# Query and key parts through a DRAM scratch instead of direct copies into the matmul stack

## The edit

For each batch row the six parts are stored once to a DRAM scratch (`spill`), one store of 256 KB for a part. A pair of units (eight heads) is then loaded from there with five loads: three parts and two parts for each of q and k, and one load that brings the last q part and the last k part. The part index of k runs backwards so that the parts a load needs lie together. The columns of the q and k weights and biases are permuted on the host, so that the 16 partitions of a unit's head dimension are strided in the scratch and both units of a pair lie together; rope's access patterns follow. The bias rows come straight from DRAM on ScalarE's queue, as does the rope table; ScalarE makes the high part. Some GpSimd memsets move behind the first layer norm. `parts` may be overwritten as soon as the old row's stores are done. TURNS is a new order.

The diff, cut to its core (of TURNS the first lines; memsets, declarations and waits that only follow new names are left out):

```diff
--- before.py
+++ after.py
@@ the steps in order @@
 TURNS = """
-bias ln_stats*2 ln_apply weights ln_apply xt weights*2 proj.0.0.0.01 xt weights proj.0.0.0.2 weights
-proj.0.0.0.3 proj.0.0.1.0123 proj.0.1.0.0 weights proj.0.1.0.123 proj.0.1.1.0123 qkt*2 mid*2 qkt*2 mid
-proj.0.0.3.0 mid ln_stats*2 proj.0.0.3.123 proj.0.1.2.0123 proj.0.1.3.01 proj.0.0.2.0 stack.0.0 stack.0.1
...
+ln_stats*2 weights*6 ln_apply*2 xt*2 proj.0.1.0.0 ln_stats*2 ln_apply*2 proj.0.0.1.01 bias proj.0.0.1.2
+proj.0.1.0.12 bias proj.0.0.0.0 proj.0.1.0.3 proj.0.0.1.3 proj.0.0.0.123 experts proj.0.1.1.0123 proj.0.0.2.0123
+qkt*2 proj.0.0.3.0 mid proj.0.0.3.123 mid qkt*2 spill.0.1.0 mid spill.0.0.0 proj.0.1.2.012 proj.0.1.3.0
+proj.0.1.2.3 proj.0.1.3.1 spill.0.0.1 mid spill.0.1.1 spill.0.0.2 xt proj.0.1.3.23 gate_a proj.1.0.0.0 ln_stats
+proj.1.0.0.12 xt ln_stats spill.0.1.2 weights*2 proj.1.0.0.3 proj.1.1.0.01 seed proj.1.1.0.23 proj.1.0.3.01
+proj.1.0.2.0 stack.0.0 row stack.0.3 row rmax*2 proj.1.0.3.2 seed stack.0.1 proj.1.0.3.3 proj.1.0.1.0 row
+proj.1.0.2.1 seed row rmax*2 seed proj.1.0.1.1 row rmax proj.1.0.2.23 row rmax proj.1.0.1.2 seed row*2 ln_apply
+msplit rmax*2 proj.1.0.1.3 seed*2 qkt row rmax proj.1.1.1.01 mt row rmax ln_apply seed proj.1.1.1.2 mid row rmax
+proj.1.1.1.3 row rmax seed tt*2 qkt xt qkt mid stack.0.2 row rmax row rmax tt*2 qkt spill.1.1.0 seed
...
-        w_raw = stack[:, :, :, :].rearrange("p a h s -> p (a h s)").bitcast(F32)
+        spill = [nc.dram_tensor(f"spill{b}", (6, P // 2, 2, 4 * S), BF16, kind="Internal").ap()
+                 for b in range(NB)]
+        w_raw = stack[:, :, :, :, :].rearrange("p g a h s -> p (g a h s)").bitcast(F32)
...
         expert_raw = ctx_n[:, 0, :]
-        BC = 4 * E // P
-        bias_raw, bias_hi, bias_lo = o_t[:, 0, 0:BC], o_t[:, 0, BC:2 * BC], o_t[:, 0, 2 * BC:3 * BC]
+        bias_raw = o_t[:, 0:4, :].rearrange("p (c u) s -> p c (u s)", c=2)
+        bias_hi = o_t[:, 4:6, :].rearrange("p u s -> p (u s)")
...
+        def part_of(w, i, t):
+            return parts[:, (i, 5 - i)[w], :, t * P:(t + 1) * P]
...
                 sp.dma_start(raw, source[:, k:k + 2, :]).then_inc(w_in[i], 16)
-                if i == 1:
-                    sp.wait_ge(bias_split, 1)
-                    sp.wait_ge(bias_zeroed, 1)
-                    for row, part in enumerate((bias_hi, bias_lo)):
-                        sp.dma_start(bias_rows[row:row + 97:32, 0:E].rearrange("c (p j) -> c p j", j=BC).bitcast(F32),
-                                     part).then_inc(bias_rows_in, 16)
+                if i == NWQ - 1:
                     sp.dma_start(v_bias[:, :], bias[0:1, 2 * E:3 * E].broadcast_to([P, E])).then_inc(v_bias_in, 16)
-                    sp.dma_start(rope_t[:, :, :, :], rope.rearrange("(t p) a d -> p t a d", p=P)).then_inc(rope_in, 16)
...
                 kind = step[0]
+                if kind == "spill":
+                    _, b, w, i = step
+                    sp.wait_ge((qh_ready, mid_ready, parts_ready)[i], 4 * b + 3 + w)
+                    sp.dma_start(spill[b][(i, 5 - i)[w], :, :, :], parts[:, (i, 5 - i)[w], :, :].rearrange("p g s -> p (g s)")
+                                 ).then_inc(spilled[w], 16)
                 if kind == "stack":
-                    _, b, u = step
-                    sp.wait_ge(parts_ready, 4 * (b + 1))
+                    _, b, g = step
+                    for w in range(2):
+                        sp.wait_ge(spilled[w], 48 * (b + 1))
                     if b:
-                        sp.wait_ge(t_full, 3 * (NU * (b - 1) + u + 1))
-                    for slot, (qp, kp) in enumerate(((0, 0), (0, 1), (0, 2), (1, 0), (1, 1), (2, 0))):
-                        sp.dma_start(stack[D * slot:D * (slot + 1), :, 4 * u:4 * u + 4, :],
-                                     parts[D * u:D * (u + 1), qp:4 + kp:3 + kp - qp, :, :]).then_inc(stack_in[u], 16)
+                        sp.wait_ge(t_full, 3 * (NU * (b - 1) + 2 * g + 2))
+                    kept = spill[b].rearrange("a (d g) u n -> a d g (u n)", g=NG)[:, :, g, :]
+                    for p0, terms in ((0, 3), (48, 2)):
+                        for w, part in ((0, 0), (1, 6 - terms)):
+                            sp.dma_start(stack[p0:p0 + D * terms, g, w, :, :].rearrange("p h s -> p (h s)"),
+                                         kept[part:part + terms, :, :]).then_inc(pair_in[g], 16)
+                    sp.dma_start(stack[80:96, g, :, :, :].rearrange("p a h s -> p a (h s)"),
+                                 kept[0:6:5, :, :].rearrange("a d n -> d a n")).then_inc(pair_in[g], 16)
...
                     rest = part_rest[:, r % 2, :].rearrange("p (g n) -> p g n", g=4)
-                    pw = parts[:, 3 * w:3 * w + 3, :, t * P:(t + 1) * P]
                     pool.wait_ge(mid_ready, r + 1)
-                    pool.tensor_tensor(pw[:, 2, :, :], rest, pw[:, 1, :, :], ALU.subtract).then_inc(parts_ready, 1)
+                    pool.tensor_tensor(part_of(w, 2, t), rest, part_of(w, 1, t), ALU.subtract).then_inc(parts_ready, 1)
...
         def _(act):
-            act.dma_start(bias_raw, bias.rearrange("o (p j) -> (o p) j", p=P)).then_inc(bias_in, 16)
+            act.wait_ge(bias_zeroed, 1)
+            for c, row in ((0, 0), (0, 1), (1, 1)):
+                act.dma_start(bias_raw[row:row + 97:32, c, :], bias.rearrange("o (r e) -> (o r) e", e=E)).then_inc(bias_in, 16)
+            act.dma_start(rope_t[:, :, :, :], rope.rearrange("(t p) a d -> p t a d", p=P)).then_inc(rope_in, 16)
...
                 kind = step[0]
+                if step == ("bias", 0):
+                    act.wait_ge(bias_in, 48)
+                    nc.scalar.activation(bias_hi.bitcast(F32R), bias_raw[:, 0, :], ACT.Copy).then_inc(bias_hi_done, 1)
...
                     wait_misc_full(act, step)
-                    if b and nth[step] % 4 == 0:
-                        for u in range(NU):
-                            act.wait_ge(stack_in[u], 96 * b)
-                    nc.scalar.activation(parts[:, 3 * w, :, t * P:(t + 1) * P],
+                    if b and t == 0:
+                        act.wait_ge(spilled[w], 48 * b)
+                    nc.scalar.activation(part_of(w, 0, t),
...
                     wait_misc_read(act, ("qkt", b, t, w))
-                    nc.scalar.activation(parts[:, 3 * w + 1, :, t * P:(t + 1) * P],
+                    nc.scalar.activation(part_of(w, 1, t),
...
+            dve.memset(bias_raw, 0.0).then_inc(bias_zeroed, 1)
...
             link(last)
-            dve.memset(bias_rows[:, :].bitcast(F32), 0.0).then_inc(bias_zeroed, 1)
...
                 kind = step[0]
-                if kind == "bias":
-                    dve.wait_ge(bias_in, 16)
-                    link(dve.tensor_copy(bias_hi.bitcast(F32R), bias_raw))
-                    dve.tensor_tensor(bias_lo.bitcast(F32R), bias_raw, bias_hi, ALU.subtract).then_inc(bias_split, 1)
+                if step == ("bias", 1):
+                    dve.wait_ge(bias_hi_done, 1)
+                    dve.tensor_tensor(bias_rows[:, :], bias_raw[:, 1, :], bias_hi, ALU.subtract).then_inc(bias_split, 1)
...
                         dve.wait_ge(rope_done, r - 1)
-                    q = misc(step)[:, :].rearrange("p (h d) -> p h d", d=D)
-                    dve.tensor_tensor(qk_rot[:, t, w, :].rearrange("p (h d) -> p h d", d=D), q,
-                                      cos_t[:, t:t + 1, :].broadcast_to([P, H, D]), ALU.mult)
+                    cos = cos_t[:, t, :].unsqueeze(1).unsqueeze(3).broadcast_to([P, 4, D, NU])
+                    sin = sin_t[:, t, :].rearrange("p (a d) -> p a d", a=2).unsqueeze(1).unsqueeze(4)
+                    dve.tensor_tensor(qk_rot[:, t, w, :].rearrange("p (g d u) -> p g d u", g=4, u=NU),
+                                      misc(step)[:, :].rearrange("p (g d u) -> p g d u", g=4, u=NU), cos, ALU.mult)
                     dve.tensor_tensor(
-                        rope_sin_part[:, r % 2, :].rearrange("p (h a d) -> p h a d", a=2, d=HALF),
-                        misc(step)[:, :].rearrange("p (h a d) -> p h a d", a=2, d=HALF)[:, :, ::-1, :],
-                        sin_t[:, t, :].rearrange("p (a d) -> p a d", a=2).unsqueeze(1).broadcast_to([P, H, 2, HALF]),
-                        ALU.mult).then_inc(misc_freed(step), 1)
+                        rope_sin_part[:, r % 2, :].rearrange("p (g a d u) -> p g a d u", g=4, a=2, u=NU),
+                        misc(step)[:, :].rearrange("p (g a d u) -> p g a d u", g=4, a=2, u=NU)[:, :, ::-1, :, :],
+                        sin.broadcast_to([P, 4, 2, HALF, NU]), ALU.mult).then_inc(misc_freed(step), 1)
...
                     b, u = U // NU, U % NU
-                    pe.wait_ge(stack_in[u], 96 * (b + 1))
+                    pe.wait_ge(pair_in[u // 2], 80 * (b + 1))
...
                         last = pe.matmul(row_bank[n % 2][:, h * P:(h + 1) * P],
-                                         stack[0:96, 0, 4 * u + h, t * P:(t + 1) * P],
```

(75 more changed lines are left out.)

21 lines of the change are left out of this document (5 added, 16 removed).

## The program it belongs to

```
xn = layernorm(x)                                  # x: 4 x 256 x 512, f32
q, k, v = split(xn @ qkv_w + qkv_b)                # 32 heads of 16
q, k = rope(q), rope(k)                            # halves of a head turned by cos and sin of the position
scores = (q @ k^T) / sqrt(16) + (1 - causal) * -66504
s = (softmax(scores) @ v) @ out_w + out_b
gates = softmax over the top 2 of 4 of (xn @ router_w^T)
g = silu(sum over e of gates[e] * ((xn @ A[e]^T) @ B[e]^T) * 4)
out = x + s * g
```

## Baseline

| | |
|---|---|
| time, median of 2 runs | 230.82 us (230.7 to 230.94) |
| time of the profiled execution | 230.81 us |
| its span | 229.0 us |
| TensorE (PE) busy | 206.1 us, 90% |
| weight loads (PEld) busy | 163.7 us, 71% |
| VectorE (DVE) busy | 162.4 us, 71% |
| ScalarE (ACT) busy | 140.7 us, 61% |
| GpSimd (POOL) busy | 125.7 us, 55% |
| granted TensorE clock | 1.00 in all stretches read |
| DMA | 22.30 MB, 97 GB/s on average |

### One profiled run, no edit

The page is one execution under the profiler, slowest core; times in us unless marked ns, Lnnn a source line. Parts: engine busy times, 40 slices in busy tenths (PEclk is TensorE's granted clock), DMA queues, the critical chain, the costliest instruction groups (busy, mean ns, idle before and its releaser), DMA issues.

```text
span 229.0 us, 5609 instructions
## 1 busy us (share of the span) xinstructions
PE 206.1 (90%) x1920; PEld 163.7 (71%) x1920; DVE 162.4 (71%) x364; ACT 140.7 (61%) x278; POOL 125.7 (55%) x237
## 2 busy tenths in 40 slices
PE   7689789989779899999899999779989989899993
PEld 7458688767667677679697878578877758677672
DVE  6675477998956698796748788667768669962552
ACT  2461532545858767676965785658777777867520
POOL 7209981467739564754655563719743644656401
PEclk9999999999999999999999999999999999999999
DMA  6899105545520455555025556520454555301102
GB/s 194 243 403 332 64 16 103 106 87 103 106 43 3 83 98 100 97 96 94 3 53 90 98 91 137 93 52 0 82 135 88 103 121 105 81 3 48 50 0 92
DMA packets 15817, 22.30 MB, mean 97 GB/s; under 512 B 5166, under 2 KB 5422, under 8 KB 15790
## 3 DMA queue, kind: packets, MB, share of 16 engines
q1 hardware_dynamic: 14686, 21.62, 42.0%
q10 hardware_dynamic: 1104, 0.34, 0.6%
HBM read 7.00 MB, written 2.10 MB: 40 GB/s over the span
## 4 chain that ended last, share of the span: by engine, by line
SPq 47%; PE 22%; DMA 10%; POOL 8%; ACT 5%; issue 5%; DVE 2%; DVEq 0%; ACTq 0%
SPq L345 45%; DMA stack<-parts 5%; PE o_bank L885 4%; POOL parts L419 3%; DMA stack<-in_w_all 3%; PE t_bank L861 3%; POOL w_lo L405 2%; POOL qk_rot L410 2%; PE misc_bank L761 2%; PE misc_bank L762 2%; PE misc_bank L763 2%; ACT parts L478 2%; PE row_bank L834 2%; ACT parts L486 2%; PE misc_bank L802 1%
## 5 line engine op out<-in xcount | busy, mean ns | idle before, releaser
L671 DVE TENSOR_REDUCE mx<-row_bank 128x4 f32<-128x512 f32 x96 | 63.8, 685 | 15.0 <-PE row_bank L834 14.6
L439 POOL TENSOR_SCALAR_AFFINE_SELECT probs<-probs 128x256 f32<-128x256 f32 (+1 forms) x96 | 45.4, 486 | 40.3 <-ACT probs L526 38.4
L526 ACT ACTIVATE probs<-t_bank 128x512 f32<-128x512 f32 x96 | 52.9, 596 | 13.6 <-PE t_bank L861 13.4
L515 ACT ACTIVATE row_bank<-row_seed 128x512 f32<-128x512 bf16 x64 | 38.0, 602 | 20.4 <-DVE mx L671 19.3
L804 PE MATMUL misc_bank<-w_lo,x_hi 128*128 128x512 f32 (+2 forms) x128 | 44.0, 355 | 0.0
L805 PE MATMUL misc_bank<-w_hi,x_lo 128*128 128x512 f32 (+2 forms) x128 | 42.6, 344 | 0.0
L834 PE MATMUL row_bank<-stack 96*128 96x128 bf16 x384 | 34.0, 220 | 7.2 <-DMA stack<-parts 5.3
L834 PEld LDWEIGHTS row_bank<-stack 96*128 96x128 bf16 x384 | 24.1, 97 | 15.0 <-DMA stack<-parts 8.4
L802 PE MATMUL misc_bank<-w_hi,x_hi 128*128 128x512 f32 (+2 forms) x128 | 31.3, 362 | 3.5 <-ACT x_hi L469 1.9
L861 PE MATMUL t_bank<-stack 99*128 99x256 bf16 (+1 forms) x256 | 31.5, 247 | 0.7 <-ACT probs L526 0.6
L410 POOL TENSOR_TENSOR qk_rot<-qk_rot,rope_sin_part 128x512 f32<-128x512 f32 x16 | 20.4, 1280 | 12.4 <-DVE rope_sin_part L628 12.3
(11 more groups left out here) (109 smaller groups left out, 325.5 us busy)
## 6 DMA issues: line engine op xcount, KB each, us to landing
stack<-parts SPq DMA_DIRECT2D x192, 64.0 KB, 2.4
stack<-in_w_all SPq DMA_DIRECT2D x4, 512.0 KB, 6.3
out<-fin SPq DMA_DIRECT2D x7, 256.0 KB, 2.4
xs<-in_x SPq DMA_DIRECT2D x3, 512.0 KB, 10.7
stack<-in_w_all SPq DMA_DIRECT2D x2, 580.0 KB, 7.8
probs<-in_w_out SPq DMA_DIRECT2D x2, 512.0 KB, 9.8
xs<-in_x SPq DMA_DIRECT2D x2, 256.0 KB, 2.9
v_bias<-in_bias SPq DMA_DIRECT2D x1, 256.0 KB, 4.2
```

The costliest lines, as they stand in the source:

```text
L439: pool.affine_select(out=own, in_=own, compare_op=ALU.is_ge, fill=0.0, base=0, pattern=[[0, heads], [1, P]], channel_multiplier=-1).then_i ...
L515: nc.scalar.activation(row_bank[n % 2][:, :], row_seed[:, :], ACT.Copy).then_inc(row_seeded, 1)
L526: nc.scalar.activation(probs[:, n % NPR, :], t_bank[n % 2][:, :], ACT.Exp, scale=SCALE).then_inc(exp_done, 1)
L671: dve.tensor_reduce(m[:, o:o + 4, (2, 0, 1)[i]], row_bank[n_ % 2][:, :].rearrange("p (h n) -> p h n", h=4), AX.X, ALU.max).then_inc(row_ma ...
```

## Expected

TensorE was taken to bound the steady part, fed by SyncE's queue. Gains of 3.5 us (stack), 2 us (head) and 2.5 us (other gaps), less 1 us for the DRAM round trip, gave about 7 us: 224.0 us, range 217 to 230.

## On the chip

Slower: a run takes 1.2% more time than it did.

The changed kernel takes 234.17 us (median of 11 runs, 231.92 to 237.85) where the kernel before took 230.93 us (median of 10, 229.78 to 231.48): a ratio of 1.0118, with a 95% interval of 1.0079 to 1.0156. It is slower by about 1.2%. The profiled execution took 234.17 us, its span is 232.4 us (before 229.0), and TensorE is busy 208.5 us of it (before 206.1). Medians are of all runs; ratios leave out the runs that took over 1.5% more than the fastest of the same kernel.

What follows compares the result with a forecast made beforehand.

Steps and rivals of the forecast that it cites:

- The 192 issues on SyncE's queue: Line 345's copies into the stack, 44.7% of the chain of waits: 104 issues, about 62 us, replace 192, 115 us.
- Every pair of units behind the first: Stack loads within a batch row: each later pair comes in about 3 us for 7.2; a row's start gains nothing.
- 3.5 of the 5.3 us of waits for the stack: Score matmuls waiting for copies that have not landed lose 5.3 us; 3.5 us of it was to be won.
- 2 us less at the head: Start of the kernel: weight loads no longer wait for the bias, winning 2 us.
- 2.5 us of other gaps: Other TensorE gaps, caused by the late parts: 2.5 us to be won.
- The strongest way to end slower: Each of four batch rows opens about 3 us later, the new order wins nothing: 236 us; slower by over 2%: 0.10.

## Looking back

### Why the prediction was wrong

I forecast 224.0 us, 7 us of span less; the kernel took 234.17 us and became 1.2% slower. Two things made the difference, and both were measured. The main one is that the gain that I expected of the faster supply was used up by the time of the loads themselves: with loads of half the bytes in the same issues (the second unit's scores left out) the kernel took 221.94 us, a ratio of 0.9592, about 12 us less than the change; its waits for loads, 7.3 us, were gone. The other is the head of the new order, which costs about what the kernel lost: with the first steps reordered in the manner of the kernel before, the changed kernel took 231.27 us, a ratio of 1.0006, so 1.1% or 2.6 us are the head's. With both edits it took 217.82 us.

- *The 192 issues on SyncE's queue, about 115 us, become 104, about 62 us.* Right, and understated: an issue of a load holds the queue for 0.42 to 0.44 us, and the line that issues the copies fell from 44.7% of the chain of waits to 4%. It brought no time, because the DMA engines took the queue's place.
- *Every pair of units behind the first comes in about 3 us, where it took 7.2.* This is the step that failed. The 3 us are the time of five issues; to the first pair I added one landing of 2.9 us, taken from a 256 KB load that wrote all 128 partitions. That the loads of one pair follow those of another on the DMA engines had no term. A pair is 768 KB, and these loads write 48, 32 or 16 partitions. At the 195 GB/s that they moved with all engines busy, 768 KB (786 thousand bytes) take 4.0 us. In batch row 0 all four pairs were issued one behind the other, the loads landed in 6.6 and 7.3 us by the median, and the third pair was there only 15 us after the first issue, 5 us for a pair; in rows 1 to 3 they landed in 3.7 and 4.1 us. With half the bytes they landed in 2.3 and 2.2 us, less than I had assumed, and the time, 221.94 us, came out below the forecast. How the loads are laid out in their destination is part of it: with the same bytes of rows 1 to 3 spread over 96 and 64 partitions, in rows of 2 KB for 4, they landed in 3.2 and 2.9 us, and the kernel took 231.49 us, a ratio of 0.9999. Whether the partitions or the rows did it is open, and the rest of the loads' price was not taken apart.
- *3.5 of the 5.3 us of waits for the stack go.* They rose to 7.3 us. Waits of 2.8 us for 12 KB of maxima came on top, which I had not thought of: a copy that was issued at 180.6 us, while a pair's loads were under way, landed 4.75 us later.
- *2 us less at the head, because the weight loads don't wait for the bias.* This term had the wrong sign: the idle time of the first 30 us rose from 6.0 to 9.3 us. The weights did come earlier (the last one's high part was made at 14.0 us, for 17.1), but I read the new order only as far as its loads. It lets VectorE make four low weight parts before the layer norm, so that TensorE's first transposes start at 13.93 us for 7.07. Moving the norm alone forward didn't help, because a 4.0 us wait for the bias rows, behind the next layer norm on the same engine, took its place.
- *2.5 us of other gaps.* The direction was right and the size too small: from 100 to 150 us alone TensorE is busy 49.91 us for 47.51, and from 30 to 200 us the idle time beside the waits for the stack and the maxima fell from 12.6 - 5.3 = 7.3 us to 10.4 - 7.3 - 2.8 = 0.3 us. Of the 7.0 us won, the waits for loads and maxima took back 4.8 us, and the head has 3.3 us more idle time than before.
- *The clock.* The sum has no term for it. The gaps became fewer and longer, and behind some of them the granted clock fell to 0.50: from 12 to 22 us after 6.9 us of idle time, and for 3.4 us at 186 us after a wait of 1.8 us. Of the 3.4 us by which the span grew, 1.0 us is idle time; the other 2.4 us are TensorE's busy time for the same number of matmuls, 208.5 us for 206.1. The kernel before, whose longest wait of TensorE was 1.7 us, kept 1.00 in its profiled execution. What the clock costs by itself was not settled: with 112 opening transposes for 32, which kept the granted clock at 1.00 until 25 us, the kernel took 237.42 us; TensorE then waited for the bias rows instead.

The strongest way to end slower that I named, each row opening 3 us later because a pair waits for all five loads, at 236 us, was nearer the truth than the forecast. It had the loads at the start of a row right, and not their rate; and its 236 us is not the sum of its own terms, because four times 3 us on 230.8 us would be about 243 us.

### What to carry to other kernels

Before merging many small copies into few large ones, work out the time on the DMA engines, bytes over the rate that this very shape of transfer reaches in the trace, and not the landing time of another shape; if the engines become the limit, the issue slots that were saved are worth nothing. An order of steps that was tuned to one supply has to be read again from its first line when the supply changes: look at which engine stands between the first loads and the first matmul. And look for small urgent transfers behind the new large ones.

### What the hardware showed that was not expected

The busy share of the DMA engines is no measure of bytes. At a share of about 1.05 the loads into 48, 32 and 16 partitions moved 195 GB/s, where weight loads into all 128 moved 410 at 1.04; the copies of the kernel before, into 16 partitions, moved 105 GB/s at a share of 0.59. With the destination spread over 64 or 96 partitions that lie across all of the memory, in rows of 2 KB, the rate per share rose from 201 to 308 GB/s; with half the bytes, in rows of 2 KB in the same few partitions, it was 320.

The Trainium skill, page "SBUF — State Buffer", section "Door 1: The DMA port swizzle", says that the rate of a transfer depends on how many of 16 ports its partitions reach, that partitions 0 to 63 reach no more than 0 to 31, and gives for transfers of 1 MiB 104 GB/s for 16 partitions, 189 to 196 for 32 to 64, and 328 for 128. The 195 GB/s of the stack loads agrees with the middle figures. The 105 GB/s of the copies into 16 partitions doesn't test the first, because the engines were busy for a share of only 0.59, and the weight loads, with several under way, went higher than the last. Whether the ports made the difference no run here shows, because the loads into more partitions had shorter rows too.

TensorE's clock fell behind some waits and not behind others of the same length: the changed kernel stayed at 1.00 after a wait of 2.5 us at 55.5 us, and fell after one of 1.8 us at 183.6 us. The two kernels with half the load bytes, whose score matmuls never wait for a load, also repeated best: within 0.4 and 0.7 us over four runs each, where the kernel before spread over 4.9 us (13 runs) and 4.1 us (13 runs) beside them. What makes the difference was not looked into.
